# A mixture-of-experts block whose first 14 tiles run between the last steps of the images: one change, predicted and then measured

## The chip, the cores and the metric

The kernel runs on one core of one Trainium2 chip, in one launch. The metric is the device time of that core in microseconds (us). Five engines work side by side, each through its own list of instructions in order: PE (TensorE, the matrix multiplier), DVE (VectorE), ACT (ScalarE), POOL (GpSimd) and SP (SyncE, which here only starts transfers). They meet at semaphores. What one engine waits for, and what stands queued behind that wait, decides the time.

## The reference

Sixteen images of 4 x 128 x 256 numbers go through three parts, each of which is added to the last one's result:

```python
h = tok(x)                       # four groups mixed by a softmax of 4 weights per channel: 128 x 256 per image
h = h + attn(layernorm(h))       # 16 causal heads of 16, over the 128 rows of one image
h = h + ffn(layernorm(h))        # over all 16 * 128 = 2048 rows (tokens)

# ffn, for each token x of 256 numbers
shared = silu(x @ sg.T) * (x @ su.T) @ sd.T          # one expert for all, inner size 256
scores = sigmoid(x @ gate.T) + gate_bias              # 64 experts in 8 groups
# the 4 best groups, in them the 6 best experts, weights scaled to sum 1
routed = sum over the 6 chosen e of  w_e * ( silu(x @ eg_e.T) * (x @ eu_e.T) ) @ ed_e.T   # inner size 128
ffn = shared + routed
```

All of it is float32. Every token chooses 6 of 64 experts, which makes 12,288 (token, expert) pairs.

## The kernel before, in words

**The steps of the images.** An image passes through a pipeline of steps b = -2 ... 18, written out in a row for every engine. Step b projects queries and keys of image b+2, computes values of image b+1, scores, softmax and the product with the values of image b, the output projection of image b-1, the second layernorm and the gate of image b-2, and the places of image b-3: which row of a big table in HBM (`slot_rows`, one region for each expert) each of its six copies goes to. POOL then sends those six copies of image b-3 there with six indirect transfers (L431). From step 16 on there is no image left for the scores: steps 16, 17 and 18 hold only the later parts of the last images.

**Between the steps and the tiles.** `selsum` counts the choices. After step 18, PE turns the count around (L1342 to L1344), DVE and PE make the table of the tiles from it (L1035 to L1067): for each tile of 128 rows its expert, its first row, the place of the expert's weights in a ring of eight (`wring`) and whether they must be loaded. The semaphore `tab_ready` tells that the table is there. The shared expert of the first four images (`shared_up`, `shared_down`, "the shared quarter") is computed here too: its four products upwards stand in steps 16 to 18 (`FIRST_CHUNK`, L1172), its products downwards behind the table (L1351).

**The tiles.** For each tile SP loads the expert's weights, if they are new, and the 128 rows (`load_tile`, into `xring`, 12 buffers). PE turns the rows (L1371), ACT copies the gate and up weights to a work buffer (`settle`, L614) and the turned rows out of PSUM (L623), PE multiplies upwards (`up_done`), ACT applies silu (L628), DVE multiplies the halves (L1086), PE multiplies downwards, DVE weighs the result into one of four buffers `y` (`weigh`, L1079), and POOL sends its rows to `y_rows` in HBM (L460). A buffer of `y` may be written again when its transfer has landed (`y_out`). The steps of neighbouring tiles overlap by one. 96 tiles are written out, then turns of six follow as long as the table has tiles; in this run it has 114.

**The end.** For every image SP loads the six rows of each token back, DVE and POOL add them and the shared expert, and ACT stores the result.

The order on every engine is the order of the code. Nothing reorders it.

Of the kernel before, what the change touches and what calls it, by code (L numbers as in the profile page):

```python
# [38 lines left out]
TURNS = -(-(NTILES - SURE) // G)  # L39
NT = SURE + TURNS * G  # L40
NTAB = NT + 2
RING = 8
NY = 4
# [24 lines left out]
def build(nc, x, w1t, b1, w2t, b2, wqkv, bqkv, wo, bo, gate, gbias, sgu, sd, wexp, const, out):  # L68
# [4 lines left out]
    with ExitStack() as ctx:  # L73
# [106 lines left out]
        tab_i = sb("tab_i", [1, NTAB, 4], I32)  # L180
        rank_i = sb("rank_i", [1, NTAB], I32)
        slot_i = sb("slot_i", [1, NTAB + U], I32)
# [6 lines left out]
        y = sb("y", [P, NY, D])  # L189
# [18 lines left out]
        fin_sb = flat[:, at:at + NFIN * TOPK * D].rearrange("p (i k n) -> p i k n", k=TOPK, n=D)  # L208
        xt = probt[:, 0:2, 0:KT, :]
        silu, ht = probt[:, 2:4, 0, :], probt[:, 2:4, 2, :]  # L210
# [19 lines left out]
        for name in ("consts_ready", "sum_act", "sum_dve", "tok_chain", "tok_hid", "tok_tanh",  # L230
# [9 lines left out]
                     "up_done", "silu_done", "ht_ready", "down_done", "wst_ready", "pads_zero", "pads_ready", "y_ready",  # L240
                     "fin_half", "fin_two", "fin_pair", "fin_ready"):
# [32 lines left out]
        TABLES = 4  # L274

# [34 lines left out]
        def _(sp):  # L310
# [59 lines left out]
            def drain(n):  # L370
                sp.wait_ge(xt_in[n % U], 16 * (n // U + 1))
                sp.wait_ge(w_in[n % U], 16 * (n // U + 1))
# [4 lines left out]
            sp.wait_ge(S("tab_ready"), TABLES)  # L377
# [11 lines left out]
        def _(pool):  # L389
# [63 lines left out]
            pool.wait_ge(S("tab_ready"), TABLES)  # L453

            def scatter_tile(t):
                q, a = t % U, t % NY
# [5 lines left out]
                    out_offset=bass.IndirectOffsetOnAxis(ap=xring[:, q, TO_AT:TO_AT + 1].bitcast(I32), axis=0),  # L462
                    in_=y[:, a, :], in_offset=None, bounds_check=TOKENS * TOPK + NY * P - 1,
                    oob_is_err=False).then_inc(y_out[a], 16)
            tile_loop(pool, scatter_tile, 0, lambda n: None)
# [7 lines left out]
        def _(act):  # L473
# [34 lines left out]

            def step(b, par):
                a, v, cc, d, q = b + 2, b + 1, b - 1, b - 2, 1 - par  # L510
                if b == 1:
                    mixing_exp(2)
# [609 lines left out]
        def _(pe):  # L1122
# [57 lines left out]
            def step(b, par):  # L1180
# [77 lines left out]
                if has(b):  # L1258
                    scores()
# [236 lines left out]
```

## Time and profile before

| | |
|---|---|
| three runs, median | 481.5 us (480.55 to 484.93) |
| the profiled execution's own time | 486.67 us |
| its span | 484.7 us |
| TensorE: busy, share of the span | 420.2 us, 87% |
| VectorE | 298.2 us, 62% |
| ScalarE | 282.0 us, 58% |
| GpSimd | 248.0 us, 51% |
| mean granted clock of TensorE over the span | 0.964 |

How to read it: the profile is one execution, so all sums below are made against its 486.67 us, of which the span (first to last instruction) is 484.7 us. That execution is 5.2 us longer than the median of the three timed runs. The shares are means over stages with different limits: first the steps of the images, then a hand-over between roughly 213 and 251 us, then the tiles up to 435 us, then the end. "Granted clock" is the share of TensorE's full speed that the chip granted in a stretch: 1.00 is 2.4 GHz, 0.50 is 1.2 GHz.

### The profile page before, as it was taken

What the parts mean: (1) busy time and instruction counts of PE and PEld (TensorE: products, weight loads), DVE (VectorE), ACT (ScalarE), POOL (GpSimd) and SP (SyncE); (2) the same over time, 40 slices, a digit from 0 to 9 for tenths busy, and PEclk for the clock granted to TensorE, in tenths of its full rate; (3) what the DMA queues carried; (4) which work ended last, traced back from release to release, by engine and by line L of the source; (5) the groups of instructions that cost most, each with busy time, mean ns of one, the idle gap of its engine ahead of it and who ended that gap; (6) DMA issues with size and microseconds to landing.
All of it is one profiled execution on the core that took longest, in us unless ns stands there. A gap on an engine that the chain in (4) does not pass through costs nothing. (4 is left out here: it accounts for less than half of the span.)

```text
span 484.7 us, 13834 instructions
## 1 busy us (share of the span) xinstructions
PE 420.2 (87%) x4324; PEld 340.7 (70%) x4324; DVE 298.2 (62%) x1029; ACT 282.0 (58%) x709; POOL 248.0 (51%) x283
## 2 busy tenths in 40 slices
PE   1657989999999999776479999999999999988995
PEld 1536667777777777553169998998999998973663
DVE  3782678999899997875623434444444444440987
ACT  4165588786777888553116666666667767650000
POOL 1060001666556657667724565665666666660442
PEclk9998899999999999997769999999999999997999
DMA  8999990222212221222246688677678767745997
GB/s 269 339 352 290 297 278 10 71 82 84 69 67 78 80 79 68 78 78 99 98 132 178 194 257 264 190 215 235 196 226 255 232 169 225 220 138 192 392 364 292
DMA packets 56481, 90.05 MB, mean 186 GB/s; under 512 B 7719, under 2 KB 43690, under 8 KB 56400
## 3 DMA queue, kind: packets, MB, share of 16 engines
q1 hardware_dynamic: 44016, 61.69, 42.0%
q0 software_dynamic: 10080, 25.29, 14.5%
q10 hardware_dynamic: 2304, 2.10, 1.2%
q8 instruction: 39, 0.64, 0.6%
q14 instruction: 42, 0.34, 0.2%
HBM read 84.00 MB, written 40.82 MB: 258 GB/s over the span
## 5 line engine op out<-in xcount | busy, mean ns | idle before, releaser
L460 POOL DMA_INDIRECT y_rows<-y,xring x114 | 112.2, 984 | 81.7 <-issue 64.3
L1124 PE MATMUL ps_low<-probt,vaug 128*128 128x128 f32 x912 | 122.7, 278 | 0.0
L1124 PEld LDWEIGHTS ps_low<-probt,vaug 128*128 128x128 f32 x912 | 112.2, 194 | 1.1 <-ACT probt L623 0.6
L614 ACT COPY vaug<-wring 128x512 f32 x115 | 70.9, 617 | 37.0 <-issue 32.4
L1086 DVE TENSOR_TENSOR probt<-probt,ps_low 128x128 f32<-128x128 f32 x114 | 32.7, 287 | 91.7 <-issue 77.8
L1124 PE MATMUL ps<-wring,probt 128*128 x228 | 68.8, 384 | 1.1 <-DVE probt L1086 0.9
L1079 DVE TENSOR_SCALAR y<-ps,xring 128x256 f32<-128x256 f32 x114 | 54.6, 479 | 14.4 <-DMA y_rows<-y,xring 12.5
L431 POOL DMA_INDIRECT slot_rows<-row,slot_ix x48 | 48.7, 1015 | 16.9 <-issue 16.9
L431 POOL DMA_INDIRECT slot_rows<-xring,slot_ix x48 | 47.2, 983 | 15.6 <-issue 15.3
L397 POOL TENSOR_TENSOR rs<-rv,minus_half 128x2 f32<-128x2 f32 (+1 forms) x20 | 13.1, 656 | 79.0 <-DVE nm L760 78.9
L766 DVE TENSOR_REDUCE nmax<-ps_low 128x8 f32<-128x1024 f32 x32 | 38.9, 1218 | 14.7 <-PE ps_low L1124 14.7
L628 ACT ACTIVATE probt<-ps_low 128x128 f32<-128x128 f32 x114 | 31.7, 278 | 25.1 <-PE ps_low L1124 25.0
L1371 PE MATMUL ps_low<-const_sb,xring 128*128 128x128 f32 x230 | 44.3, 275 | 1.7 <-DMA xring<-slot_rows 1.7
L623 ACT COPY probt<-ps_low 128x256 f32<-128x256 f32 x115 | 42.7, 372 | 4.5 <-PE ps_low L1371 4.4
L1371 PEld LDWEIGHTS ps_low<-const_sb,xring 128*128 128x128 f32 x230 | 32.3, 142 | 14.1 <-issue 2.0
L517 ACT ACTIVATE probt<-ps_low 128x512 f32<-128x512 f32 x64 | 33.0, 603 | 7.8 <-PE ps_low L1124 7.6
L1124 PE MATMUL ps_low<-x_sb,sgu_sb 128*128 128x512 f32 x64 | 33.1, 671 | 4.1 <-issue 4.1
L1124 PEld LDWEIGHTS ps<-wring,probt 128*128 128x128 f32 x228 | 34.6, 192 | 2.4 <-issue 2.3
L1124 PE MATMUL ps<-xnt,wqkv_sb 128*128 128x128 f32 x256 | 34.6, 291 | 0.5 <-ACT xnt L568 0.5
L1124 PEld LDWEIGHTS ps<-xnt,wqkv_sb 128*128 128x128 f32 x256 | 31.4, 200 | 3.5 <-issue 2.8
L470 POOL TENSOR_TENSOR x_sb<-x_sb 128x256 f32<-128x256 f32 x16 | 13.3, 833 | 28.7 <-DVE x_sb L1102 28.7
L1124 PEld LDWEIGHTS ps_low<-x_sb,sgu_sb 128*128 128x128 f32 x64 | 13.5, 218 | 19.1 <-issue 19.0
(198 smaller groups left out, 722.5 us busy)
## 6 DMA issues: line engine op xcount, KB each, us to landing
wring<-wexp SPq DMA_DIRECT2D x115, 384.0 KB
xring<-slot_rows SPq DMA_DIRECT2D x115, 129.0 KB, 2.3
x_sb<-y_rows SPq DMA_DIRECT2D x16, 768.0 KB, 7.4
slot_rows<-pads SPq DMA_DIRECT2D x1, 8256.0 KB, 35.6
x_sb<-x SPq DMA_DIRECT2D x3, 2048.0 KB, 17.8
slot_rows<-pads SPq DMA_DIRECT2D x5, 516.0 KB, 8.7
x_sb<-x SPq DMA_DIRECT2D x4, 512.0 KB, 5.0
out<-h_all ACTq DMA_DIRECT2D x16, 128.0 KB, 6.3
```

The lines of the kernel that those rows point to most:

```text
L431: nc.gpsimd.indirect_dma_start(out=slots_dram, out_offset=bass.IndirectOffsetOnAxis(ap=slot_ix[:, e % NROW, k:k + 1], axis=0), in_=row_of( ...
L460: nc.gpsimd.indirect_dma_start(out=y_dram, out_offset=bass.IndirectOffsetOnAxis(ap=xring[:, q, TO_AT:TO_AT + 1].bitcast(I32), axis=0), in_ ...
L470: nc.gpsimd.tensor_tensor(f[:, 0, :], f[:, 0, :], f[:, 1, :], ALU.add).then_inc(S("fin_two"), 1)
L517: nc.scalar.activation(probt[:, g].rearrange("p a k -> p (a k)"), psQ[g][:], ACT.Exp).then_inc(S("exp_done"), 1)
L614: nc.scalar.copy(wst[:, v % 2, :], wring[:, ds(slots.pop(v), 1), 0:KT * 2 * INTER].rearrange("p a n -> p (a n)")).then_inc(S("wst_ready"), 1)
L623: nc.scalar.copy(xt[:, u % 2].rearrange("p a k -> p (a k)"), psT[u % 2][:, 0:D]).then_inc(S("xt_ready"), 1)
L628: nc.scalar.activation(silu[:, t % 2, :], psS[t % 2][:, 0:P], ACT.Silu).then_inc(S("silu_done"), 1)
L766: nc.vector.tensor_reduce(nmax[:, two, :], ps_low[:, two, :].rearrange("p g (a k) -> p g a k", a=GH), axis=AX, op=ALU.max, negate=True).th ...
L1079: nc.vector.tensor_scalar(y[:, a, :], ps[6 + v % 2][:, 0:D], xring[:, v % U, W_AT:W_AT + 1], None, ALU.mult).then_inc(S("y_ready"), 1)
L1086: nc.vector.tensor_tensor(ht[:, t % 2, :], silu[:, t % 2, :], psS[t % 2][:, P:2 * P], ALU.mult).then_inc(S("ht_ready"), 1)
L1124: return nc.tensor.matmul(*a, **k)
L1371: last = nc.tensor.transpose(psT[u % 2][:, k * P:(k + 1) * P], xring[:, uq, k * P:(k + 1) * P], ident)
```

## The change: what it does

**Fourteen tiles come early.** After image 8 is counted (step 12), three small products and some DVE operations in steps 12 to 14 (`full_products`, `first_read`, `first_table`) find the *full* blocks of 128 rows that the experts have by then, and make a table of the first 14 of them. Worked out from the reference's own choices for these inputs, there are 42 such blocks after nine images, so all 14 early tiles are full (three tiles of expert 0, three of expert 2, five of expert 6, three of expert 24). These 14 tiles are then run inside steps 16 to 18 and inside the making of the second table, at places that three tables name (`FIRST_AT` of PE, ACT and DVE). The second table counts what is left, 100 tiles. Its experts start from expert 0 again, so the weights of those four experts are loaded a second time.

**Silu of the early tiles.** ACT applies tanh of half the argument instead of silu, and DVE makes silu of it with two operations (`first_step`) where one stood.

**The shared quarter moves** behind the 14th tile, all four products upwards in a row, then the products downwards; the first late tile stands behind it on PE.

**One ring for x and y.** The rows of a tile and its result share one ring of 32 buffers (`xy`, in memory that held input images); the result overwrites the rows. `weigh` no longer waits for `y_out`. POOL sends the 14 early results after all its transfers of image rows. The results downwards use other PSUM banks (4 and 5).

**A small move in step 16**: the statistics of the last image's layernorm (`aggregate`, `root_terms`) stand earlier on DVE.

```diff
+FIRST = 14
+SEEN = 9
+COUNT_AT, CUM_AT, PAST_AT = SEEN + 3, SEEN + 4, SEEN + 5
+XY = 32
...
 # SP
-                wait(sp, y_out[uq % NY], 16 * ((u - U) // NY + 1))
-                sp.dma_start(xring[:, uq, :], slots_dram[ds(row_at.pop(t), P), :]).then_inc(xt_in[uq], 16)
+                wait(sp, y_out[u % NY], 16 * ((u - XY) // NY + 1))
+                sp.dma_start(xy[:, u % XY, :], slots_dram[ds(row_at.pop(t), P), :]).then_inc(xt_in[uq], 16)
...
-            sp.wait_ge(S("tab_ready"), TABLES)
+            sp.wait_ge(S("first_ready"), FIRST_TABLES)
             for t in range(-1, AT_ONCE - 1):
                 load_weights(t)
             sp.wait_ge(padded, 16 + 16 * (DEAD // NY))
             for n in range(NROW):
+                sp.wait_ge(scattered[n], 16 * TOPK * len(range(n, SEEN, NROW)))
+            for t in range(-1, FIRST - 1):
+                load_tile(t)
+
+            sp.wait_ge(S("tab_ready"), TABLES)
+            for t in range(FIRST - 1, FIRST - 1 + AT_ONCE):
+                load_weights(t)
+            for n in range(NROW):
                 sp.wait_ge(scattered[n], 16 * TOPK * NB // NROW)
-            tile_loop(sp, load_tile, -1, drain)
+            load_tile(FIRST - 1)
+            tile_loop(sp, load_tile, FIRST, drain)
...
 # POOL
-            pool.wait_ge(S("tab_ready"), TABLES)
...
-            tile_loop(pool, scatter_tile, 0, lambda n: None)
+            for t in range(FIRST):
+                scatter_tile(t)
+            pool.wait_ge(S("tab_ready"), TABLES)
+            tile_loop(pool, scatter_tile, FIRST, lambda n: None)
...
 # ACT
+            def first_step(t):
+                if t + 1 < FIRST:
+                    settle(t + 1)
+                    copy_xt(t + 1)
+                if t >= 0:
+                    act.wait_ge(S("up_done"), t + 1)
+                    wait(act, S("ht_ready"), t - 1)
+                    nc.scalar.activation(silu[:, t % 2, :], psS[t % 2][:, 0:P], ACT.Tanh, scale=0.5).then_inc(
+                        S("silu_done"), 1)
+
+            FIRST_AT = {(NB, 1): (-1, 0), (NB, 2): (1,), (NB, 3): (2, 3),
+                        (NB + 1, 0): (4,), (NB + 1, 1): (5,), (NB + 1, 2): (6,), (NB + 1, 3): (7, 8, 9, 10)}
...
-                if isinstance(b, int) and b == NB + 1:
-                    shared_silu(0)
+                first_tiles(b, 3)
             image_loop(act, step, -2, NB + 1)
+            for t in range(11, FIRST):
+                first_step(t)
+            shared_silu(0)
             act.wait_ge(S("tab_ready"), TABLES)
...
 # DVE
+            def weigh(v):
+                dve.wait_ge(S("down_done"), v + 1)
+                nc.vector.tensor_scalar(xy[:, v % XY, 0:D], ps[4 + v % 2][:, 0:D], xy[:, v % XY, W_AT:W_AT + 1], None,
+                                        ALU.mult).then_inc(S("y_ready"), 1)
+
+            def first_step(t):
+                dve.wait_ge(xt_in[t % U], 16 * (t // U) + 16)
+                dve.wait_ge(S("silu_done"), t + 1)
+                nc.vector.scalar_tensor_tensor(out=gated[:, t % 2, :], in0=silu[:, t % 2, :], scalar=1.0,
+                                               in1=psS[t % 2][:, 0:P], op0=ALU.add, op1=ALU.mult).then_inc(
+                    S("gated"), 1)
+                dve.wait_ge(S("gated"), t + 1)
+                wait(dve, S("down_done"), t - 1)
+                nc.vector.scalar_tensor_tensor(out=ht[:, t % 2, :], in0=gated[:, t % 2, :], scalar=0.5,
+                                               in1=psS[t % 2][:, P:2 * P], op0=ALU.mult, op1=ALU.mult).then_inc(
+                    S("ht_ready"), 1)
+                if t >= 1:
+                    weigh(t - 1)
+
+            FIRST_AT = {(NB, 0): (0,), (NB, 1): (1,), (NB, 3): (2,), (NB, 4): (3,),
+                        (NB + 1, 0): (4,), (NB + 1, 2): (5, 6), (NB + 1, 3): (7,), (NB + 1, 4): (8,),
+                        (NB + 2, 0): (9,), (NB + 2, 2): (10,)}
...
             nc.vector.tensor_copy(nt_b[:], nt_f[:, 1:2]).then_inc(S("t_rows"), 1)
+            first_step(11)
             dve.wait_ge(S("t_cum"), 1)
...
+            first_step(12)
             dve.wait_ge(S("t_past"), 1)
...
+            nc.vector.tensor_copy(tab_i[:, late, 0], tab[:, 3, :]).then_inc(S("tab_ready"), 1)
+            for t in range(13, FIRST):
+                first_step(t)
+            weigh(FIRST - 1)
...
 # PE
-            FIRST_CHUNK = {(NB, 2): 0, (NB, 3): 1, (NB + 1, 2): 2, (NB + 2, 1): 3}
...
+            def first_step(t):
+                if t + 1 < FIRST:
+                    turn_x(t + 1)
+                if t >= 0:
+                    up(t)
+                if t + 1 < FIRST:
+                    read_slot(t + 1)
+                if t >= 1:
+                    down(t - 1)
+
+            FIRST_AT = {(NB, 0): (-1,), (NB, 1): (0,), (NB, 2): (1,), (NB, 3): (2, 3),
+                        (NB + 1, 1): (4, 5), (NB + 1, 2): (6,), (NB + 1, 3): (7, 8), (NB + 2, 1): (9, 10)}
...
             mm(psC[0:1, 0:NTAB], nt_f[:, 3:4], past[:], start=True, stop=True).then_inc(S("t_past"), 1)
+            for t in range(13, FIRST):
+                first_step(t)
+            down(FIRST - 1)
+            pe.wait_ge(S("ht_ready"), FIRST)
+            pe.wait_ge(S("xt_ready"), FIRST)
+            for m in range(4):
+                shared_up(0, m)
+            pe.wait_ge(S("y_ready"), FIRST)
             shared_down(0)
             pe.wait_ge(S("tab_ready"), TABLES)
-            pe.wait_ge(S("h2_ready"), 4)
...
+            turn_x(FIRST)
+            read_slot(FIRST)
```

The order on the engines shows the same. PE in step 17, before (`sel_b`, `base_b`, `selsum` are the places of image 14, `const_sb,xring` the turn of image 15's rows, `gate_sb` its gate, `sgu_sb` a part of the shared quarter):

```order
L1124 MATMUL ps<-sel_b,before_b 128x64
L1124 MATMUL ps<-base_b,ones_b 128x64
L1124 MATMUL ps<-selsum,ones_b 128x64
L1249 MATMUL ps<-const_sb,xring 128x128 x2
L1124 MATMUL ps<-gate_sb,x_sb 128x64 x2
L1124 MATMUL ps_low<-x_sb,sgu_sb 128x512 x2
```

And now, from the same place on (`const_sb,x_sb` into `ps_low` is the turn of a tile's rows, `probt,vaug` its product upwards, `wring,probt` the product downwards of the tile before):

```order
L1279 MATMUL ps<-selsum,ones_b 128x64
L1336 MATMUL ps_low<-const_sb,x_sb 128x128 x2
L1279 MATMUL ps_low<-probt,vaug 128x128 x4
L322 TENSOR_LOAD slot_i
L1279 ISA
L1279 MATMUL ps<-wring,probt 128x256
L1336 MATMUL ps_low<-const_sb,x_sb 128x128 x2
L1279 MATMUL ps_low<-probt,vaug 128x128 x4
L322 TENSOR_LOAD slot_i
L1279 ISA
L1279 MATMUL ps<-wring,probt 128x256
L1459 MATMUL ps<-const_sb,xring 128x128 x2
```

Two whole tile steps have moved between the places of image 14 and the turn of image 15; the shared part has left. PE from the table's last products to the first tiles of the loop, before (`past,nt_f` ends the table, `sd_sb` is the shared quarter downwards):

```order
L1124 MATMUL ps<-past,nt_f 1x164 x4
L1124 MATMUL ps<-sd_sb,x_sb 128x256 x8
L1371 MATMUL ps_low<-const_sb,xring 128x128 x2
L304 TENSOR_LOAD slot_i
L1371 MATMUL ps_low<-const_sb,xring 128x128 x2
```

And now:

```order
L1279 MATMUL ps<-past,nt_f 1x162 x4
L1279 MATMUL ps_low<-probt,vaug 128x128 x4
L1279 ISA
L1279 MATMUL ps<-wring,probt 128x256
L1279 ISA
L1279 MATMUL ps<-wring,probt 128x256
L1279 MATMUL ps_low<-x_sb,sgu_sb 128x512 x8
L1279 MATMUL ps<-sd_sb,x_sb 128x256 x8
L1336 MATMUL ps_low<-const_sb,x_sb 128x128 x2
```

The end of the 14th early tile and the whole shared quarter, upwards (`x8`) and downwards, now stand ahead of the first late tile.

## Rows read from the trace of the kernel before

**Rows 1.** The chain of waits: one transfer of results, inside the tiles. Start, us, what.
```profile
321.61 6.82 DMA y_rows<-y,xring
```
**Rows 2.** Timeline, hand-over: start, us, engine, line, operation, [idle before <- what ended it].
```profile
211.32 1.90 PE L1124 MATMUL ps<-probt,vaug 128*32 128x128 f32 x32 [0.87 <-ACT probt L517]
214.12 0.63 PE L1264 MATMUL ps<-const_sb,ot_sb 128*128 128x128 f32 x4 [0.91 <-ACT ot_sb L596]
217.84 3.65 PE L1124 MATMUL ps_low<-x_sb,sgu_sb 128*128 128x512 f32 x8
218.16 1.44 ACT L577 ACTIVATE xring<-h_all,mrs,rs 128x1280 f32<-128x1280 f32 x1
234.34 0.22 PE L1124 MATMUL ps<-ones_b,selsum 128*64 128x1 bf16 x2 [0.76 <-DVE selsum L853]
239.44 0.30 DVE L1056 CAST tab_i<-tab 1x164 int32<-1x164 f32 x1
241.67 0.14 DVE L1067 CAST more_turns<-live 1x1 int32<-1x1 f32 x1
248.76 1.42 SPq L362 DMA_DIRECT2D xring<-slot_rows  x3
250.88 0.41 PE L1371 MATMUL ps_low<-const_sb,xring 128*128 128x128 f32 x2 [1.18 <-DMA xring<-slot_rows]
```
**Rows 3.** The same timeline for POOL: first of the train, image 15's first, the last.
```profile
213.83 1.04 POOL L431 DMA_INDIRECT slot_rows<-row,slot_ix  x1 [0.59 <-issue]
...
238.30 0.96 POOL L431 DMA_INDIRECT slot_rows<-xring,slot_ix  x1 [0.30 <-issue]
...
244.63 0.96 POOL L431 DMA_INDIRECT slot_rows<-xring,slot_ix  x1 [0.30 <-issue]
```
**Rows 4.** Windows: stretch, length, busy of PE, PEld, DVE, ACT, POOL, clock, DMA.
```profile
213.20:234.34 21.14, 13.94 (x52) 7.35 (x49) 12.99 (x59) 8.20 (x13) 15.75 (x18) 0.84 0.25 88
243.19:249.70 6.51, 6.51 (x16) 4.92 (x16) 1.26 (x3) 0.62 (x1) 1.92 (x2) 0.56 0.40 124
220.00:225.00 5.00, 1.58 (x7) 0.60 (x5) 3.41 (x17) 0.00 (x0) 3.97 (x6) 1.00 0.29 103
225.00:231.80 6.80, 5.66 (x14) 2.96 (x15) 2.51 (x16) 4.76 (x7) 4.88 (x5) 0.50 0.23 81
```
**Rows 5.** Windows, shared quarter's products alone: busy of PE and PEld, clock, DMA.
```profile
213.20:234.34 21.14, 9.49 (x16) 3.54 (x16) 0.84 0.25 88
```
**Rows 6.** Windows, rows' copies (L623) alone, one a tile: busy ACT, clock, DMA.
```profile
250.80:434.90 184.10, 42.75 (x115) 0.99 0.70 212
350.80:402.00 51.20, 12.29 (x33) 1.00 0.74 223
```
**Rows 7.** Timeline of PE, one tile of the loop and the next one's start.
```profile
318.36 0.38 PE L1371 MATMUL ps_low<-const_sb,xring 128*128 128x128 f32 x2
318.58 1.06 PE L1124 MATMUL ps_low<-probt,vaug 128*128 128x128 f32 x8
319.48 0.60 PE L1124 MATMUL ps<-wring,probt 128*128 x2
319.91 0.38 PE L1371 MATMUL ps_low<-const_sb,xring 128*128 128x128 f32 x2
```
**Rows 8.** The page's groups: a tile's other operations, busy, mean ns | idle before.
```profile
L614 ACT COPY vaug<-wring 128x512 f32 x115 | 70.9, 617 | 37.0 <-issue 32.4
L623 ACT COPY probt<-ps_low 128x256 f32<-128x256 f32 x115 | 42.7, 372 | 4.5 <-PE ps_low L1371 4.4
L628 ACT ACTIVATE probt<-ps_low 128x128 f32<-128x128 f32 x114 | 31.7, 278 | 25.1 <-PE ps_low L1124 25.0
L1086 DVE TENSOR_TENSOR probt<-probt,ps_low 128x128 f32<-128x128 f32 x114 | 32.7, 287 | 91.7 <-issue 77.8
L1079 DVE TENSOR_SCALAR y<-ps,xring 128x256 f32<-128x256 f32 x114 | 54.6, 479 | 14.4 <-DMA y_rows<-y,xring 12.5
```
**Rows 9.** Timeline of DVE, start of step 15: idle of the steps before.
```profile
204.34 1.22 DVE L766 TENSOR_REDUCE nmax<-ps_low 128x8 f32<-128x1024 f32 x1 [1.93 <-PE ps_low L1124]
```
**Rows 10.** Windows, POOL's result transfers (L460) alone: busy, clock, DMA.
```profile
330.00:340.00 10.00, 7.33 (x8) 1.00 0.75 220
```

More of the change, by code:

```diff
@@ L891, in shared_out, with lf, first_read @@
                     nc.vector.tensor_tensor(hb, hb, psD[n % 2][:, 0:D], ALU.add).then_inc(S("h2_ready"), 1)
+            fn = [0]
+            def lf(ins):
+                link(ins, "full_chain", 0, fn)
+            counts = psC[0:E, 96:97]
+            def first_read(b):
+                if b == COUNT_AT:
+                    dve.wait_ge(S("full_count"), 1)
+                    nc.vector.tensor_scalar(full_i[:, 0:1], counts, 0.0, None, ALU.add).then_inc(S("full_read"), 1)
+                if b == CUM_AT:
+                    dve.wait_ge(S("full_cum"), 1)
+                    nc.vector.tensor_copy(full_cum[:], counts).then_inc(S("full_read"), 1)
+                if b == PAST_AT:
+                    dve.wait_ge(S("full_past"), 1)
+                    nc.vector.tensor_copy(picked[:], psC[0:1, 96:96 + 3 * FIRST]).then_inc(S("full_read"), 1)
@@ L985, in step @@
                     routed(k)
+                first_tiles(b, 4)
+                first_table(b)
                 if b in PART_AT:
@@ L1169, in shared_down, with read_slot, turn_x @@
                          lambda k: sd_sb[:, k, :]).then_inc(S("shared_done"), 1)
-            FIRST_CHUNK = {(NB, 2): 0, (NB, 3): 1, (NB + 1, 2): 2, (NB + 2, 1): 3}
-            def shared_between(b, k):
-                part = FIRST_CHUNK.get((b, k)) if isinstance(b, int) else None
-                if part is not None:
-                    shared_up(0, part)
+            slots = {}
+            def read_slot(t):
+                slots[t], = loaded(slot_i[0:1, t + 2:t + 3], PE, (RING - 1,))
+            def turn_x(u):
+                pe.wait_ge(xt_in[u % U], 16 * (u // U) + 16)
+                wait(pe, S("xt_ready"), u - 1)
+                for k in range(KT):
+                    last = nc.tensor.transpose(psT[u % 2][:, k * P:(k + 1) * P], xy[:, u % XY, k * P:(k + 1) * P], ident)
+                last.then_inc(S("xt_done"), 1)
@@ new lines, in up, with down @@
+            def up(t):
+                pe.wait_ge(S("xt_ready"), t + 1)
+                pe.wait_ge(S("wst_ready"), t + 1)
+                wait(pe, S("ht_ready"), t - 1)
+                for m in range(2):
+                    last = both(psS[t % 2][:, m * P:(m + 1) * P],
+                                lambda k: wst[:, t % 2, (2 * k + m) * INTER:(2 * k + m + 1) * INTER],
+                                lambda k: xt[:, t % 2, k, :])
+                last.then_inc(S("up_done"), 1)
+            def down(v):
+                pe.wait_ge(S("ht_ready"), v + 1)
+                wait(pe, S("y_ready"), v - 1)
+                mm(ps[4 + v % 2][:, 0:D], ht[:, v % 2, :], wring[:, ds(slots[v], 1), KT * 2 * INTER:WCOLS],
+                   start=True, stop=True).then_inc(S("down_done"), 1)
@@ new lines, in _, with full_products @@
+            FULL_AT = (COUNT_AT, CUM_AT, PAST_AT)
+            def full_products(b):
+                if b == COUNT_AT:
+                    mm(psC[0:E, 96:97], selsum[:, 0:E], ones_b[:, 0:1], start=True, stop=True).then_inc(
+                        S("full_count"), 1)
+                if b == CUM_AT:
+                    pe.wait_ge(S("full_rows"), 1)
+                    mm(psC[0:E, 96:97], upto_b[:], full_b[:], start=True, stop=True).then_inc(S("full_cum"), 1)
+                if b == PAST_AT:
+                    pe.wait_ge(S("full_rows"), 2)
+                    for k in range(3):
+                        last = mm(psC[0:1, 96 + k * FIRST:96 + (k + 1) * FIRST], full_f[:, k:k + 1], full_past[:],
+                                  start=True, stop=True)
+                    last.then_inc(S("full_past"), 1)
```

221 lines of the change are left out of this document (140 added, 81 removed).

## The prediction, made before the changed kernel was run

> **What bounds the kernel now.** I read the chain of waits first, then the timeline of the hand-over, then windows. Inside the tiles the chain runs mostly over PE, with pieces such as a landing of 6.82 us for one tile's results [rows 1]. Ahead of the tiles it runs over POOL and the last landing of image rows, so the hand-over is the place to look at.
>
> PE ends the last product of image 15 at 211.32 + 1.90 = 213.22 [rows 2]. The first tile's turn starts at 250.88: 37.7 us in which PE does no tile. Four things happen there. The count of the choices reaches PE at 234.34, after image 15's chain over all engines. The table is complete at 241.67 + 0.14 = 241.8. The shared quarter's products downwards fill 243.19 to 249.70, at a granted clock of 0.56 [rows 4]. And POOL sends image rows one behind the other from 213.83 to 244.63, image 15's six from 238.30 [rows 3]. SP starts the tiles' rows at 248.76 [rows 2], when the last of these has landed. So POOL's train ends this stage, and PE had time to spare: from 213.20 to 234.34 it was busy 13.94 us, of which 9.49 were the shared quarter [rows 4, 5], which leaves 4.45 us for the images.
>
> In the tiles PE is the bound. One tile takes 319.91 - 318.36 = 1.55 us [rows 7], and from 350.80 to 402.00 there are 33 tiles in 51.2 us, 1.552 each [rows 6]. The whole loop takes 184.1 us [rows 6] for 114 tiles [rows 8], 7.2 us more than 114 x 1.552 = 176.9.
>
> **The loop after the change.** 100 tiles x 1.552 = 155.2 us. Of the 7.2 us one tile's way through all engines stays: turn 0.38, copy 0.37, upwards 1.06, silu 0.28, multiply 0.29, downwards 0.60, weigh 0.48 [rows 7, 8], with 0.3 for hops 3.8 us. The other 3.4 us I let go: DVE waited 12.5 us for landings of results [rows 8], a wait that the ring of 32 takes from DVE, and the first tiles ran at the low clock after the idle hand-over. The loop is 159.0 us, **25.1 us less**. If none of the 3.4 us went, it would be 14 x 1.552 = 21.7.
>
> **The hand-over after the change.** It is now PE's own work, in three legs from 213.22.
>
> *To the count.* PE does the images' 4.45 us and eleven tile steps, 11 x 1.55 = 17.05. What no tile covers: the wait for image 15's softmax output, 0.91, and for the last count, 0.76 [rows 2]; the first tile's copies of weights and rows with nothing beside them, 0.62 + 0.37 [rows 8]; and ACT's operation of 1.44 us on five copies of rows [rows 2], which stands ahead of tile copies in step 16 and in step 17, 2.88. I add 0.1 us a tile for crossings of four engines, 1.1. Waits 6.6, leg 28.1, so the count is at 241.3 instead of 234.34. DVE is close behind: 12.99 us of its own [rows 4] and eleven times two multiplies and a weighing, 0.29 x 2 + 0.48 = 1.06, make 24.7 of 28.1; ACT comes to 8.20 + 11 x 1.27 = 22.2. The low end is no wait at all, 21.5. The high end is every tile's chain bare: 3.8 instead of 1.55 on eleven tiles, 24.8 more for the 6.6 counted, so 18.2 later. I take the low part, since each tile step on PE also holds the turn of the next tile and the product downwards of the last.
>
> *To the end of tile 13.* Its multiply stands on DVE behind the table up to L1056, which takes 239.44 + 0.30 - 234.34 = 5.4 us [rows 2], and behind two more tile steps, 2.1; PE then multiplies downwards, 319.91 - 319.48 = 0.43. Leg 7.9, to 249.2. PE's own part (three tiles, 4.7) is less.
>
> *The shared quarter.* Upwards: eight records take 3.65 us at full clock [rows 2], sixteen 7.3. DVE's last multiply of 512 columns I estimate at 0.8 from the 0.48 for 256 [rows 8]. Downwards: 6.51 us at a clock of 0.56 [rows 4], at full clock 3.65. Before, the first of these lay in PE's gaps and the last under POOL's train; now 11.75 us stand alone, to 261.0.
>
> What else could end later? Image 15's rows: POOL's train needs 248.76 - 238.30 = 10.5 us from its start to SP's first load, and the load 250.88 - 248.76 = 2.1 [rows 2, 3]; started at the count, 241.3, that is 253.9, 7 us ahead of PE. The table: 7.4 us from the count and three DVE tile steps, 3.2, is there at 251.9. So the first late tile starts at 261.0 instead of 250.9: **10.1 us more**.
>
> **The small edits.** The early table is 5, 7 and 12 DVE operations in steps 12 to 14, at 0.14 to 0.30 each [rows 2]: 1.7 to 3.6 us in the worst step, where DVE had 1.93 us idle at a step's end [rows 9]. I take nothing; the bound is 1.7. The two operations for silu I price as the multiply of the same size; at the weighing's 0.48 they would add 0.19 x 28 = 5.3 us on DVE, of which its slack holds 3.4. Four weight loads are added. SP starts weights and rows up to seven tiles, 10.9 us, ahead, longer than the slowest landing here, 6.82 [rows 1]; I take nothing. Fourteen row loads move on SP from the loop to steps 15 and 16, with DMA at a share of 0.25 [rows 4]. On POOL the 14 early results stand behind image 15's rows: train end 241.3 + 244.63 + 0.96 - 238.30 = 248.6, then at POOL's fastest pace of eight in 10 us [rows 10] 17.5 us, to 266.1. The first late result is ready at 261.0 + 3.8 = 264.8, so POOL starts one tile behind, and the ring holds 32.
>
> **Sum.** -25.1 + 10.1 = -15.0 us: the profiled 486.67 us becomes 471.7. That execution stands 5.2 us above the median of 481.5, so I set the difference against the median: **466.5 us**.
>
> **Rivals.**
> *A, bare hand-overs (0.15).* The image chain and the tiles share every queue, and one late operation holds both. For it: DVE is filled to 24.7 of 28.1 us. Against: the loop already overlaps these chains. Half of the 18.2 us of the high end gives 466.5 + 9.1 = 475.6.
> *B, slower: POOL becomes the bound of the tiles (0.04).* It has 114 results to send from 248.6 on. To be done by 434.9, where the loop ended, it may take 186.3 / 114 = 1.63 us each. With four transfers in flight and every landing like the slowest, it takes (6.82 + 0.96) / 4 = 1.95, the 0.96 being a transfer's own time on POOL [rows 1, 3]; 222 us, to 470.9, 36 us later than 434.9: 517 us. The point is a mean landing of 4 x 1.63 - 0.96 = 5.6 us. Against: POOL sends eight in 10 us where it has to [rows 10].
> *C, the low clock (0.07).* The clock fell to 0.50 at 225.0 after a stretch, 220 to 225, in which PE was busy 1.58 of 5 us [rows 4]. If it fell in one of the waits again and the shared quarter ran at the low level, that adds 7.3 + 3.65 = 11.0 us: 477.5; if the 14 tiles did as well, another 21.7, 499. Against: with the tiles PE is busy 21.5 of 28.1 us. The Trainium skill ("TensorE: Matmul & The Clock Gate", section "What's actually happening") says that the slow level is the default and that activity lifts it; by that rule the early tiles themselves keep the level up and C falls away. The trace agrees as far as the stretch of 1.58 us goes.
> *D, the tiles are not what they should be (0.02).* Were the 14 blocks not full, the loop would keep more than 100 tiles, and the gain would shrink by 1.55 us for each; but 42 full blocks are there, so the 114 tiles stay 114.
>
> **Numbers.** My forecast has a chance of 0.72. Its own range goes from no wait in the first leg, 459.9, to 472, where the 3.4 us of the loop stay and the small edits cost 2. With A and the milder C the range is 459 to 476. A measurement tells about 1%, 4.8 us, from no change. Faster by more: the forecast, two thirds of A, D: 0.83. Within: the rest of A and part of C, 0.10. Slower: B and the worse C, 0.07.
>
> **What would show it.** Steps 12 to 15 keep their pace and PE ends image 15 near 213. PE is busy over three quarters of the stretch to the count, which comes near 241, at a clock of 1.0; if the count comes near 250, A. The shared quarter takes 11 to 12 us on PE in one piece, and the first late tile follows at once, near 261, without a wait for rows or weights; if it waits there, the train or the reload is the bound and my third leg is not. The loop shows 1.55 us a tile and no DVE wait for landings. POOL's lag in the loop shrinks; if it grows, B. I am wrong if the first late tile starts after 270, or if tiles in the loop take more than 1.6 us.

## The result, and the profile after

The changed kernel took 470.69 us (median, 467.36 to 471.58) beside 483.22 for the kernel before: a ratio of 0.973, 95% interval 0.968 to 0.978. Run again later in one session with other kernels it took 469.16 beside 484.58: 0.969 (0.965 to 0.974). One run of the kernel before in that session, 489.61 us, fell in the slow state and is left out of both figures; ratios are of means. The forecast, 466.5 on 481.5, is a ratio of 0.969. The profiled execution took 471.01 us by itself.

From the page of the kernel after: the span, busy time of three engines, and the granted clock in 40 slices.

```profile
span 469.1 us, 13799 instructions
...
PE 417.9 (89%) x4332; PEld 338.6 (72%) x4332; DVE 303.7 (65%) x1071; ACT 282.2 (60%) x708; POOL 247.9 (53%) x283
...
PEclk9979799999999999999999999999999999997999
```

PE is now busy 89% of the span, against 87% before. The dip of the clock that the kernel before shows in its hand-over is gone.

The hand-over, from the end of image 15's last product (216.03) to the first late tile, as windows over the three legs of the forecast. Columns: stretch, length, busy us of PE, PEld, DVE, ACT, POOL, granted clock, DMA share, GB/s.

```profile
216.03:242.27 26.24, 22.22 (x165) 18.83 (x164) 21.44 (x89) 18.59 (x46) 18.39 (x20) 1.00 0.59 177
242.27:250.46 8.19, 7.10 (x49) 5.29 (x50) 6.69 (x29) 3.62 (x8) 5.76 (x6) 1.00 0.23 83
250.46:261.96 11.50, 10.56 (x34) 5.94 (x32) 5.12 (x15) 1.81 (x3) 8.89 (x9) 1.00 0.62 197
```

Legs of 26.2, 8.2 and 11.5 us, 45.9 in all, against 28.1, 7.9 and 11.75 forecast. The first row answers to the first of [rows 4]: there the clock was 0.84 and PE busy 13.94 of 21.14 us.

What PE waits for in these legs (timeline of PE: start, us, operation, [idle before <- what ended it]):

```profile
216.74 0.66 PE L1475 MATMUL ps<-const_sb,ot_sb 128*128 128x128 f32 x4 [0.34 <-ACT ot_sb L665]
...
225.03 1.16 PE L1279 MATMUL ps_low<-probt,vaug 128*128 128x128 f32 x8 [0.66 <-ACT probt L552]
...
237.98 0.20 PE L1279 MATMUL ps<-sel_b,before_b 128*128 128x64 bf16 x1 [0.47 <-DVE sel_b L893]
...
242.27 0.23 PE L1279 MATMUL ps<-ones_b,selsum 128*64 128x1 bf16 x2 [0.91 <-DVE selsum L909]
...
249.93 0.69 PE L1279 MATMUL ps<-wring,probt 128*128 x2 [1.09 <-DVE probt L1021]
...
258.43 3.69 PE L1279 MATMUL ps<-sd_sb,x_sb 128*128 128x256 f32 x16 [0.94 <-DVE x_sb L939]
261.96 0.60 PE L1336 MATMUL ps_low<-const_sb,x_sb 128*128 128x128 f32 x4
```

No wait reaches 1.1 us, and the last row has none: the first late tile follows the shared quarter at once. The answer to [rows 6], row copies (now L552) over the loop and over a stretch inside it:

```profile
261.96:421.10 159.14, 37.52 (x101) 1.00 0.74 225
350.00:400.00 50.00, 11.91 (x33) 1.00 0.73 223
```

From the page of the same kernel, the group of DVE's weighing (busy, mean ns | idle before):

```profile
L1009 DVE TENSOR_SCALAR x_sb<-ps,x_sb 128x256 f32<-128x256 f32 x114 | 54.5, 478 | 1.1 <-PE ps L1279 1.0
```

The loop is 159.1 us, (159.14 - 3.8) / 100 = 1.55 for a tile, and DVE's 12.5 us of waits for landings [rows 8] are gone. POOL, answering to [rows 3]: image 15's first and last row transfer, the first and the last early result, the first late one.

```profile
242.93 0.96 POOL L459 DMA_INDIRECT slot_rows<-xring,slot_ix  x1 [2.39 <-issue]
...
249.25 0.96 POOL L459 DMA_INDIRECT slot_rows<-xring,slot_ix  x1 [0.30 <-issue]
250.52 1.01 POOL L486 DMA_INDIRECT y_rows<-x_sb  x1 [0.30 <-issue]
...
267.32 0.98 POOL L486 DMA_INDIRECT y_rows<-x_sb  x1 [0.30 <-issue]
268.61 0.98 POOL L486 DMA_INDIRECT y_rows<-x_sb  x1 [0.30 <-DMA y_rows<-x_sb]
```

The 14 early results take 18.1 us (250.52 to 268.61). The first late result was weighed at 266.67, so POOL starts 1.9 us behind.

### The profile page after: what moved, and what is told of

Its sections match the earlier page's. It is cut to its first block, busy times and chain, and to the rows that moved or that the text cites. A ratio compares the mean times of both kernels' runs of the same rounds, so it can differ in the third digit from the quotient of the medians.

```text
span 469.1 us, 13799 instructions
## 1 busy us (share of the span) xinstructions
PE 417.9 (89%) x4332; PEld 338.6 (72%) x4332; DVE 303.7 (65%) x1071; ACT 282.2 (60%) x708; POOL 247.9 (53%) x283
## 4 chain that ended last, share of the span: by engine, by line
PE 62%; DVE 15%; ACT 9%; issue 7%; SPq 4%; DMA 2%; ACTq 1%; POOLq 0%; POOL 0%; DVEq 0%
PE ps_low L1279 31%; PE ps L1279 24%; PE ps_low L1336 4%; DVE nmax L822 3%; ACT probt L584 3%; PE ps L1459 2%; ACT kpair L590 2%; SPq L380 1%; SPq L369 1%; SPq L322 1%; ACT qt L597 1%; ACT wring L511 1%; DMA x_sb<-slot_rows 1%; DVE h_all L806 1%; DMA x_sb<-x 1%
## 5 line engine op out<-in xcount | busy, mean ns | idle before, releaser
L486 POOL DMA_INDIRECT y_rows<-x_sb x114 | 112.2, 984 | 63.2 <-issue 49.3
L1279 PEld LDWEIGHTS ps_low<-probt,vaug 128*128 128x128 f32 x912 | 110.8, 192 | 4.6 <-ACT probt L552 4.0
L1241 DVE TENSOR_TENSOR probt<-probt,ps_low 128x128 f32<-128x128 f32 x100 | 28.8, 288 | 89.4 <-issue 81.9
L459 POOL DMA_INDIRECT slot_rows<-xring,slot_ix x48 | 47.2, 983 | 17.7 <-issue 17.4
L1009 DVE TENSOR_SCALAR x_sb<-ps,x_sb 128x256 f32<-128x256 f32 x114 | 54.5, 478 | 1.1 <-PE ps L1279 1.0
L552 ACT COPY probt<-ps_low 128x256 f32<-128x256 f32 x115 | 42.8, 372 | 5.8 <-PE ps_low L1336 5.6
L1336 PE MATMUL ps_low<-const_sb,x_sb 128*128 128x128 f32 x230 | 44.1, 274 | 0.2
L683 ACT ACTIVATE probt<-ps_low 128x128 f32<-128x128 f32 x100 | 27.8, 278 | 20.2 <-PE ps_low L1279 20.2
L1336 PEld LDWEIGHTS ps_low<-const_sb,x_sb 128*128 128x128 f32 x230 | 31.6, 142 | 11.4 <-issue 0.7
L1279 PE MATMUL ps<-xnt,wqkv_sb 128*128 128x128 f32 x256 | 36.8, 303 | 0.5 <-ACT xnt L637 0.5
L1279 PEld LDWEIGHTS ps<-xnt,wqkv_sb 128*128 128x128 f32 x256 | 33.6, 212 | 3.7 <-issue 2.8
L1279 PE MATMUL ps_low<-x_sb,sgu_sb 128*128 128x512 f32 x64 | 31.3, 646 | 4.1 <-issue 4.1
```

Source lines behind the costliest of these rows:

```text
L459: nc.gpsimd.indirect_dma_start(out=slots_dram, out_offset=bass.IndirectOffsetOnAxis(ap=slot_ix[:, e % NROW, k:k + 1], axis=0), in_=row_of( ...
L486: nc.gpsimd.indirect_dma_start(out=y_dram, out_offset=bass.IndirectOffsetOnAxis(ap=xy[:, q, TO_AT:TO_AT + 1].bitcast(I32), axis=0), in_=xy ...
L552: nc.scalar.copy(xt[:, u % 2].rearrange("p a k -> p (a k)"), psT[u % 2][:, 0:D]).then_inc(S("xt_ready"), 1)
L683: nc.scalar.activation(silu[:, t % 2, :], psS[t % 2][:, 0:P], ACT.Silu).then_inc(S("silu_done"), 1)
L1009: nc.vector.tensor_scalar(xy[:, v % XY, 0:D], ps[4 + v % 2][:, 0:D], xy[:, v % XY, W_AT:W_AT + 1], None, ALU.mult).then_inc(S("y_ready"), 1)
L1241: nc.vector.tensor_tensor(ht[:, t % 2, :], silu[:, t % 2, :], psS[t % 2][:, P:2 * P], ALU.mult).then_inc(S("ht_ready"), 1)
```

## The experiments

Loop means here: from the first turn of a late tile to the end of the last weighing; hand-over: from image 15's last product to that turn; end: what follows the last weighing.

**The ring alone.** The kernel before with rows and results in one ring of 32 (the weighing, its lines shortened at the dots):

```diff
-                wait(dve, y_out[a], 16 * (v // NY))
-                nc.vector.tensor_scalar(y[:, a, :], ..., xring[:, v % U, W_AT:W_AT + 1], ...
+                nc.vector.tensor_scalar(xy[:, v % XY, 0:D], ..., xy[:, v % XY, W_AT:W_AT + 1], ...
```

> The kernel before with the ring of 32 for rows and results alone: no early tiles, the shared quarter and the table where they were. Theory (the ring is worth the stalls of the loop and no more): before, 114 tiles took 184.1 us where 114 x 1.552 + 3.8 = 180.7 were due, and DVE waited 12.5 us for landings. With the ring DVE waits for no landing, the loop takes 180.7 to 182, and the time falls by 2 to 3.4 us, ratio 0.993 to 0.996. Rival (DVE's waits lay in its slack, the excess was the low clock at the loop's start): the DVE wait goes, the loop stays at 184, ratio 1.000. Second rival (the ring is most of the gain of 13 us): 0.98 or less.

Measured: 483.35 against 483.81 us, 0.999 (0.996 to 1.002). Hand-over and loop:

```profile
212.92:251.79 38.87, 25.41 (x77) 14.79 (x77) 21.03 (x90) 9.22 (x15) 24.69 (x27) 0.69 0.30 98
251.79:433.10 181.31, 179.63 (x1370) 166.61 (x1370) 78.07 (x228) 124.01 (x343) 110.25 (x113) 0.99 0.70 215
```

The loop came out as the theory had it, 2.7 us shorter than before; the hand-over was 1.2 us longer than in [rows 2]. The time came out as the rival had it: 0.5 us gained, between 1.7 gained and 0.8 lost.

**The old limit of four put back into the changed kernel.**

```diff
                 dve.wait_ge(S("down_done"), v + 1)
+                if v >= FIRST:
+                    wait(dve, y_out[v % NY], 16 * (v // NY))
```

> The changed kernel, in which DVE's weighing of a late tile again waits until the result four tiles ahead has landed, as with the old ring of 4; the early tiles are as changed. Theory: DVE's waits for landings come back, and more than 12.5 us of them, since POOL sends the first late results behind the 14 early ones; the loop gets 2 to 6 us longer than 159.1. Rival (results were never on the path of PE): DVE waits, the loop stays at 159 to 160 us and the time at that of the changed kernel.

Measured: 470.80 us, 0.972 (0.967 to 0.977), the same as the changed kernel. DVE waits for landings again, more than before the change:

```profile
L1011 DVE TENSOR_SCALAR x_sb<-ps,x_sb 128x256 f32<-128x256 f32 x114 | 54.6, 479 | 17.7 <-DMA y_rows<-x_sb 16.7
```

Of 16.7 us of DVE waits 1.9 reach the loop (161.0 us against 159.1), just under the 2 to 6 of the theory. The time lies 0.1 us above one median of the changed kernel and 1.6 above the other. With the first run: the ring is worth 0 to 2 us; these runs do not tell where in between.

**The kernel before once more.**

> The kernel before once more, unchanged, for a second look at its loop. Theory (the execution profiled first was a long one of its kind, 486.67 us against medians of 483.2 and 483.8, and part of the 7.2 us above 114 x 1.552 was particular to it; the kernel with the ring alone took 181.3 us for the loop and yet gained 0.1%): the loop takes 181 to 183 us instead of 184.1, with less than 12.5 us of DVE waits for landings. Rival (the loop of the kernel before always takes 184): 183.5 to 184.5 us, and the ring alone is worth the difference to 181.3.

Measured: span 483.9, 485.90 us by itself. Hand-over, loop and end:

```profile
213.20:250.67 37.47, 22.35 (x77) 13.27 (x77) 20.91 (x90) 9.13 (x15) 24.38 (x27) 0.77 0.31 103
250.67:433.06 182.39, 180.14 (x1370) 165.11 (x1370) 78.81 (x228) 124.19 (x343) 110.27 (x113) 1.00 0.72 214
433.06:483.91 50.85, 40.46 (x120) 24.30 (x120) 31.49 (x55) 3.58 (x6) 15.19 (x18) 0.93 0.79 298
```

The theory held: 182.4 us, with 8.4 us of DVE waits for landings (12.5 in [rows 8]). The loop's first products upwards show where the 1.7 us between the two executions lie. In the first profile before:

```profile
252.09 1.73 PE L1124 MATMUL ps_low<-probt,vaug 128*128 128x128 f32 x8
254.03 1.85 PE L1124 MATMUL ps_low<-probt,vaug 128*128 128x128 f32 x8
```

And in this one:

```profile
251.87 1.06 PE L1124 MATMUL ps_low<-probt,vaug 128*128 128x128 f32 x8
252.99 1.06 PE L1124 MATMUL ps_low<-probt,vaug 128*128 128x128 f32 x8
```

From 250 to 255 us the granted clock was 0.73 there and 1.00 here. The two products make 1.5 of the 1.7 us. So about half of the 3.4 us that the forecast let go was the low clock at the loop's start, in one execution. The run of the ring alone began its loop at the low clock too (1.91 and 1.48 us for these products), and its loop was still 2.7 us shorter than the first: the ring takes something off the loop, of which 0.5 us shows in the time.

**The changed kernel once more**, the partner of that run:

> The changed kernel once more, unchanged, beside the two with more early tiles and beside the kernel before on the same chip. Theory (the 2.8 us by which the profiled execution was late from image 2 on come from a low clock in 50 to 65 us, which three later executions of the same code there did not show): the ratio stays at 0.973, and over executions the start is late in some and not in others; where it is not, the third image's first reduction on DVE is at 58.3 to 60 us instead of 62.7. Rival (the change itself makes the start late): 62.6 to 62.8 again.

Measured: 469.16 us, 0.969. The three legs, loop and end:

```profile
213.32:239.54 26.22, 22.22 (x165) 18.82 (x165) 21.42 (x89) 18.57 (x46) 18.42 (x20) 1.00 0.61 187
239.54:247.72 8.18, 7.10 (x49) 5.29 (x50) 6.66 (x29) 3.58 (x8) 5.76 (x6) 1.00 0.23 82
247.72:259.22 11.50, 10.56 (x34) 5.94 (x32) 5.12 (x15) 1.81 (x3) 8.89 (x9) 1.00 0.64 194
259.22:417.90 158.68, 157.35 (x1203) 144.81 (x1201) 68.95 (x201) 108.87 (x301) 101.42 (x104) 1.00 0.74 226
417.90:467.55 49.65, 40.90 (x120) 24.77 (x120) 31.62 (x54) 3.59 (x6) 15.20 (x18) 0.90 0.79 305
```

The legs repeat to 0.02 us. Image 15 ends at 213.32, 2.7 us earlier than in the first profile, and the third image's first reduction stood at 59.88: the late start belongs to single executions (the run with the limit of four had it too, at 62.62) and not to the change, and the rival falls.

**The shared quarter left out**, on ACT and DVE too; PE's part of the edit:

```diff
-            for m in range(4):
-                shared_up(0, m)
-            pe.wait_ge(S("y_ready"), FIRST)
-            shared_down(0)
+            pe.sem_inc(S("gu_done"), 4)
+            pe.sem_inc(S("shared_done"), 4)
```

> The changed kernel with the first shared quarter (products up, silu, multiply, products down, addition) left out of the computation. Theory 1: the quarter stands alone on PE, and 11.5 us lie between its first product and the first late tile (250.46 to 261.96); behind it is the landing of image 15's rows: POOL's train ends at 250.2 and the kernel before took 5.3 us from the train's end (245.59) to the first turn (250.88), so the first late tile cannot start before 255.5, and 6.5 us fall away. Theory 2 (nothing else is near): the first late tile starts at 250.5 to 251, and all of 11.5 us fall away. Rival (the table or the reload of weights is as late as PE): under 3 us.

Measured: 467.94 us, 1.2 to 2.8 below the two medians of the changed kernel. Hand-over 254.99 - 211.95 = 43.0, 2.9 us shorter. So the rival was right, and both theories fall. The end of the table on DVE, SP's loads and PE's wait are the next three pieces of the timeline. DVE's last operation of the table:

```profile
249.29 0.14 DVE L1229 CAST more_turns<-live 1x1 int32<-1x1 f32 x1
```

SP's next loads, three of weights and three of rows:

```profile
250.34 2.18 SPq L369 DMA_DIRECT2D wring<-wexp  x3
252.84 1.41 SPq L380 DMA_DIRECT2D x_sb<-slot_rows  x3
```

PE's first late turn:

```profile
254.99 1.49 PE L1336 MATMUL ps_low<-const_sb,x_sb 128*128 128x128 f32 x4 [8.24 <-DMA x_sb<-slot_rows]
```

Image 15's rows left POOL by 246.35; SP had the table only at 249.43, then issued three weight loads (0.9 us later, for 2.2 us) and the rows, which landed 2.1 us after. The table with the 5.6 us of loads behind it is the runner-up; PE's own work ends 2.9 us later.

**The shared quarter at the end instead**, done as the other three; nothing is left out. From PE's part of the edit:

```diff
-            for m in range(4):
-                late_up(1, m)
-            for j in range(1, 4):
+            for m in range(4):
+                late_up(0, m)
+            for j in range(4):
```

> The changed kernel with the first shared quarter moved from the hand-over to the end, where it is done as the other three are, its results added from PSUM; nothing is left out. Theory (in front only 2.9 us can fall away, as the run without the quarter showed, and at the end PE is busy 40 of 45 us and gets 7.03 us upwards and 5.2 us downwards more): the first late tile 2.9 us earlier, the end 8 to 12 us longer, in all 5 to 9 us slower than the changed kernel. Rival (the end is bound by its loads, the quarter hides beside them): 2 to 3 us faster than the changed kernel, a better version.

Measured: 477.83 us, 0.988 (0.982 to 0.994), 7.1 to 8.7 us slower than the changed kernel. Hand-over, loop, end:

```profile
212.45:256.64 44.19, 30.62 (x213) 25.34 (x213) 30.49 (x127) 21.54 (x53) 31.28 (x33) 0.89 0.49 154
256.64:416.52 159.88, 158.63 (x1202) 146.02 (x1202) 68.41 (x200) 110.48 (x302) 103.58 (x107) 0.99 0.74 229
416.52:475.42 58.90, 50.73 (x160) 31.03 (x160) 32.10 (x57) 4.78 (x8) 15.70 (x18) 0.94 0.71 257
```

Against the changed kernel's second profile 1.7 us are gained ahead, 1.2 lost in the loop and 9.3 at the end, where PE got 9.8 us more to do. The work added shows nearly in full, so the rival falls. Ahead, 2.9 us were expected.

**The eleven tiles behind the images**, on ACT and DVE too; PE's part:

```diff
-            FIRST_AT = {(NB, 0): (-1,), (NB, 1): (0,), (NB, 2): (1,), (NB, 3): (2, 3), ...
+            FIRST_AT = {}
...
+            for t in range(-1, 11):
+                first_step(t)
             pe.wait_ge(S("counted"), NB)
```

> The changed kernel with the eleven tiles that run between the steps of images 13 to 15 run behind the last step instead, ahead of the last count, on PE, ACT and DVE; nothing else moves. Theory (between the steps they run in time that PE had idle): images 13 to 15 then need 18 to 21 us alone, the eleven tiles 17 us and a tile's way behind them, so the count is at 252 to 256 instead of 242.3 and the time 10 to 13 us longer than the changed kernel's. Rival (a tile between the steps holds the images' chain for as long as it would take by itself): the count at 243 to 245, the time 0 to 3 us longer.

Measured: 477.82 us, 0.987 (0.982 to 0.992): 7.1 to 8.7 us slower. The images alone, and then the tiles:

```profile
213.94:229.70 15.76, 6.57 (x32) 4.86 (x33) 10.68 (x51) 6.37 (x11) 11.71 (x15) 0.59 0.41 137
229.70:248.88 19.18, 19.18 (x136) 17.37 (x135) 11.79 (x37) 12.39 (x34) 14.61 (x16) 0.89 0.55 167
```

The count comes 34.9 us after image 15's last product instead of 26.2: running them between is worth 8.7 us. That is under the 10 to 13 of the theory, since the images alone need 15.8 us and not 18 to 21. Some 2.1 of the 8.7 us are the low clock, by an estimate from these rows: the tiles took 19.18 us of PE without a gap, at a granted clock of 0.89, where 11 x 1.55 = 17.05. The rival falls.

**One DVE multiply of an early tile twice.**

```diff
+                nc.vector.scalar_tensor_tensor(out=twice[:, t % 2, :], in0=silu[:, t % 2, :], scalar=1.0,
+                                               in1=psS[t % 2][:, 0:P], op0=ALU.add, op1=ALU.mult)
                 nc.vector.scalar_tensor_tensor(out=gated[:, t % 2, :], in0=silu[:, t % 2, :], scalar=1.0,
```

> The changed kernel in which DVE does the first of the two multiplies of each early tile twice (the extra result goes to a place that nobody reads): 0.29 us more on DVE for each of 14 tiles, 3.2 us of it ahead of the count. Theory (PE is the bound there, DVE has 26.2 - 21.4 = 4.8 us idle ahead of the count): the count moves by 0.5 to 1.5 us, the whole by at most 2. Rival (DVE's chain sets the first leg, PE waits for it): the count moves by 3.2 us and the whole by 3 to 4.

Measured: 471.74 us, 0.972 (0.965 to 0.980), and the first leg

```profile
214.48:242.14 27.66, 22.85 (x164) 19.01 (x164) 23.17 (x99) 18.80 (x46) 17.76 (x20) 1.00 0.53 157
```

It is 1.4 us longer, in the theory's range, but not for 3.2 us more on DVE: DVE's busy time rose by 1.7 us (21.44 to 23.17). Ten of the extra operations lie in the leg, and each of 0.28 to 0.29 us lets the next one start after 0.20. Four fifths of what DVE got more shows in the leg, so DVE's chain sets much of it; that PE alone bounds it is not shown.

**More early tiles**, `FIRST = 20` twice and `FIRST = 30`.

> The changed kernel with 20 early tiles instead of 14; the six more run behind the count, between the table and the shared quarter. Theory (a tile is worth something only where PE would idle; behind the count PE works nearly all the time): the first late tile starts 9.3 us later (6 x 1.55), the loop is 9.3 us shorter, the time that of the changed kernel within 1.5 us. Rival 1 (the 6 us in which PE idles between image 15's last product and the first late tile take them up): 2 to 4 us faster. Rival 2 (the rest of the table stands on DVE behind six more tile steps, so SP's loads of the late tiles' rows start late and PE waits): 2 us or more slower.

> 20 early tiles once more, now beside 14 and 30 in the same call. Theory (hand-over and loop of the first run with 20 were 55.1 + 150.3 us against 45.9 + 159.1 with 14, a sum 0.4 us larger; its lower time came from a start without the low clock): within 1.5 us of the changed kernel. Rival (20 are better): 2 to 3 us faster, ratio 0.966 to 0.969.

> The changed kernel with 30 early tiles instead of 14, the sixteen more behind the count. Theory (tiles behind the count only change places with those of the loop): the first late tile 24.8 us later, the loop 24.9 us shorter, the time within 2 us of that with 14 and with 20. Rival 1 (each six more are worth 2 us, as the first run with 20 would have it): 4 to 6 us faster than with 14. Rival 2 (30 results wait on POOL behind image 15's rows, and the ring of 32 is full when the first late rows are to be loaded): the first late tiles wait for rows, 2 us or more slower.

Measured with 20: 468.40 us, 0.966 (0.959 to 0.972), and the second time 470.05, 0.970 (0.965 to 0.975). With 30: 467.88, 0.967 (0.962 to 0.971), beside 469.16 with 14 in the same session. In the traces hand-over and loop together are 205.1 and 204.6 us in the two profiles with 14, 205.4 and 204.6 in the two runs with 20 (55.09 + 150.34, 54.75 + 149.85) and 205.3 with 30 (70.65 + 134.61). Behind the count a tile only changes places with one of the loop; 30 is not shown to beat 14.

**The end's code inside the branch that ends the loop**, on every engine; PE's call:

```diff
-            tile_loop(pe, tile_step, FIRST, drain)
+            tile_loop(pe, tile_step, FIRST, lambda n: (drain(n), end()))
```

> The changed kernel with each engine's work after the loop written inside the branch that ends the loop, so that no engine jumps over the turns that are not run; the same instructions run in the same order. Theory (the 3.55 us between the last weighing and the next start of both PE and POOL, the same to 0.06 us in four of the five other runs, are the jump): PE starts the end's first products and POOL the last transfer of results 2.5 to 3.5 us earlier, PE does not pause and keeps the high clock (its first 24 products took 13.6 us, at full clock 24 x 0.44 = 10.6), and the time falls by 2.5 to 6 us. Rival 1 (they wait for a landing, not for the jump): no change. Rival 2 (the end is bound by its loads of 12.6 MB): PE starts earlier, the end gains 2.7 us at most.

Measured: 477.81 us, 0.987 (0.980 to 0.994): slower than the changed kernel, which neither the theory nor the rivals had. From its timeline, PE at two turns of the loop, at the end's first products and later:

```profile
391.53 0.37 PE L1344 MATMUL ps_low<-const_sb,x_sb 128*128 128x128 f32 x1 [3.85 <-issue]
...
413.54 0.41 PE L1344 MATMUL ps_low<-const_sb,x_sb 128*128 128x128 f32 x2 [1.92 <-issue]
...
424.68 10.57 PE L1287 MATMUL ps_low<-x_sb,sgu_sb 128*128 128x512 f32 x24 [0.58 <-DVE x_sb L1015]
439.36 1.22 PE L1287 MATMUL ps<-h_all,const_sb 128*128 128x256 f32 x2 [4.12 <-DVE x_sb L945]
```

POOL's last transfer of results there:

```profile
428.18 0.98 POOL L488 DMA_INDIRECT y_rows<-x_sb  x1 [2.66 <-issue]
```

And the end's first products in the changed kernel's first profile:

```profile
424.64 13.60 PE L1279 MATMUL ps_low<-x_sb,sgu_sb 128*128 128x512 f32 x24 [4.07 <-issue]
```

PE's pause at the end did go, and its 24 products took 10.6 us. But the loop got 7.6 us longer (166.7), with pauses of PE at its first and third turn of six (tiles 96 and 108; none at 102). A turn that goes on now passes over the inlined code; that this makes the pauses is not shown. POOL's last transfer came 3.6 us behind the last weighing, as in the changed kernel, with the same 2.66 us of idle time ahead, so PE then waited 4.1 us for DVE, whose loads start behind that transfer.

## Why the prediction held, and where its terms were off

| term, us | forecast | first pair | second pair |
|---|---|---|---|
| start, up to image 15's last product | 0 | +2.8 | +0.1 |
| hand-over | +10.1 | +8.3 | +8.4 |
| loop | -25.1 | -24.9 | -23.7 |
| end | 0 | -1.7 | -1.2 |
| sum (spans) | -15.0 | -15.6 | -16.4 |

First pair: [rows 2, 6] against the first profile after (37.66 to 45.93, 184.05 to 159.14, 49.75 to 48.02). Second: the two kernels once more. By medians the difference is 12.5 and 15.4 us in the two sessions. That the first sum of spans comes within 0.6 us of the forecast is in part luck: a late start of 2.8 us stands against 1.8 less in the hand-over and 1.7 less at the end, none of them forecast. The median of 470.69 lies 4.2 us above 466.5: the difference is 2.5 us smaller than 15.0, and the kernel before came to 483.22 instead of the 481.5 that the forecast starts from.

- **The first leg, 28.1 forecast, 26.2 measured.** The step that missed is "waits 6.6": measured 26.24 - 22.22 = 4.0, beside work of 22.2 for 21.5. I charged ACT's operation of 1.44 us in full, twice. ACT shows it, then the tile's two copies:

```profile
233.55 1.45 ACT L646 ACTIVATE xring<-h_all,mrs,rs 128x1280 f32<-128x1280 f32 x1
234.90 0.60 ACT L545 COPY vaug<-wring 128x512 f32 x1
235.40 0.37 ACT L552 COPY probt<-ps_low 128x256 f32<-128x256 f32 x1
```

  It delays the copies, but PE has work of its own meanwhile and waits 0.66 us in each step. PE's wait for image 15's softmax output also shrank, from 0.91 to 0.34. Of PE's waits in this leg about half end with ACT and half with DVE. "PE's own work" holds for this leg in part only: of 1.7 us more on DVE 1.4 reached it.
- **Second and third leg: 8.2 and 11.5 for 7.9 and 11.75.** Their lengths came for the reason given: PE waits 1.09 us for DVE behind the table, and the quarter runs in one piece.
- **"What else could end later" named the wrong runner-up.** The rows of image 15 were not next, 7 us behind, but the table: I had it right (7.4 + 3.2 us behind the count; measured 11.05) and left out SP's three weight loads and the rows' landing behind it. The forecast's time did not hang on it, but the margin of the third leg was 2.9 us. POOL's train also started 0.66 us behind the count, not at it.
- **The loop: 159.0 forecast, 159.1 and 158.7 measured**, but its gain was sized on one execution. "The other 3.4 us I let go" holds for the sum. Of its two causes the low clock made about half, which was gone in the next execution of the kernel before (1.7 us), and the ring alone gained 0.5 us in the time. What carries the gain is 14 x 1.552 = 21.7 us of tiles.
- **Small edits at nothing.** In the second pair the images end within 0.1 us of each other, so the early table costs nothing that shows. The small move of image 15's statistics was not run by itself. POOL was forecast to be done with the early results at 266.1 and one tile behind; it was 268.3 and 1.9 us.
- **The end, -1.2 to -1.7**, was not forecast. Nothing in the change explains it: the end lies between 47.2 and 49.9 us in the runs with early tiles and an unchanged end, and between 48.7 and 50.9 in the three of the kernel before and the ring. It stays open.
- **Rivals.** A (bare hand-overs) fell: its high end adds 18.2 us to the first leg, half of which was its price, and the leg came 1.9 us shorter than forecast, with 4.0 us of waits. B fell: POOL, 1.9 us behind at first, is 0.9 us behind at the loop's end (weighed at 420.13, sent at 421.00). C did not come: the hand-over kept a granted clock of 1.00 with PE busy 22.22 of 26.24 us, while the images alone, in the run with the tiles behind them, went at 0.59, mostly the lower of the two levels (1.2 GHz), with PE busy 6.57 of 15.76. The Trainium skill ("TensorE: Matmul & The Clock Gate", section "What's actually happening") calls the low level the default, which activity lifts; the two rows agree. D fell with the tile count: 14 early, and DVE's late multiply stands 100 times in the profile.

## What to carry to other kernels

Work moved into a bound engine's idle time was worth no more than that idle time here: with eleven tiles between the images' steps the count came 8.7 us earlier than with the same tiles behind them, where PE idled 15.76 - 6.57 = 9.2 us, and six or sixteen more where PE was already busy saved nothing that could be measured. A wait counted on an engine that is not the bound is not a price: 12.5 us of DVE waits were worth 0 to 2 us of time. And for a stage that one engine will fill, follow the runner-up to its last landing before calling it far away; here the loads behind the table made 7 us of margin into 2.9.

## What the runs showed of the hardware

- The clock fell to the low level in one execution of a program and not in the next, and cost time where PE had work. In the first profile after, windows of 2 and 4 us:

```profile
50.00:52.00 2.00, 0.67 (x5) 0.44 (x6) 1.97 (x4) 0.37 (x1) 0.00 (x0) 0.98 1.09 330
52.00:54.00 2.00, 2.00 (x6) 1.33 (x6) 1.38 (x5) 0.00 (x0) 0.00 (x0) 0.50 1.10 333
54.00:58.00 4.00, 3.65 (x68) 2.82 (x67) 2.40 (x9) 0.78 (x3) 0.92 (x2) 0.50 1.11 284
```

  The clock fell to half behind a stretch in which PE was busy 0.67 of 2 us, and stayed there through six in which it was busy 5.65; in the second profile of the same kernel it was 1.00 from 52 to 58, and the third image's first reduction came at 59.88 instead of 62.71. This is the 2.8 us of the first pair. In the run of the ring alone PE was busy 0.79 of the same 2 us, the clock stayed at 1.00 from 52 to 58, and the reduction came at 59.69.
- Where PE leaves the loop over the turns that are not run it was idle for 4.07 us, with no wait that the trace shows; with the end's code inside the branch that idle time was 0.58 us, and pauses of 3.85 and 1.92 us appeared at turns that had none. POOL's last transfer started after 2.66 us of idle time in both kernels, so its pause does not come from leaving the loop over the turns; its cause stays open.
